# Head mixing: scores three halves behind the projection, second projection behind the back-transposes, rotations in other places of the order

### What does this kernel compute?

```python
def _L3_attn_ref(x, Wq, bq, Wk, bk, Wv, bv, Wo, bo):
    B, S, E = x.shape                      # 4, 512, 256
    H, D = (N_HEADS, HEAD_DIM)             # 16, 16
    q = (x @ Wq.T + bq).reshape(B, S, H, D)
    k = (x @ Wk.T + bk).reshape(B, S, H, D)
    v = (x @ Wv.T + bv).reshape(B, S, H, D)
    cos, sin = _rope_tables(S, D)
    q = _apply_rope(q, cos, sin)
    k = _apply_rope(k, cos, sin)
    qk = jnp.einsum('bshd,bstd->bsht', q, k) / jnp.sqrt(jnp.float32(D))
    att = jax.nn.softmax(qk, axis=-1)
    out = jnp.einsum('bsht,bstd->bshd', att, v)
    out = jnp.swapaxes(out, 1, 2).reshape(B, S, E)
    return out @ Wo.T + bo
...
x = _layernorm(x + _L3_attn_ref(x, ...), axis=-1)
x = _layernorm(x + _L3_ffn_ref(x, ...), axis=-1)
return x
```

### What was edited?

Scores of a half come three rounds behind its projection instead of two, and the output part five rounds behind instead of four. On TensorE the second projection of a round moves from between the two products with the values to the end of the round. On ScalarE the copy of the value rows is taken out of `rope`; the second rotation of a round now comes in the next round, behind the exponentials, and the first comes at the end of its round. VectorE's additions and GpSimd's loads of the values follow one round later.

```diff
--- before.py
+++ after.py
@@ -1827,21 +1827,22 @@
                 e.wait_ge(tail.pow_c, 1)
                 e.wait_ge(blank, 5)
                 for i in range(NH + 6):
+                    n0, n1, m = 2 * (i - 5), 2 * (i - 5) + 1, i - 1
                     if i == 1:
                         e.wait_ge(core.bias_loaded, bias_n)
                         e.tensor_tensor(core.X[:], core.X[:], core.bias[:].unsqueeze(1).broadcast_to([P, NT, D]),
                                         ALU.add).then_inc(bias_done, 1)
-                    for n in (2 * (i - 4), 2 * (i - 4) + 1):
+                    for n in (n0, n1):
                         if 0 <= n < NT:
                             tail.pool_rstd(n)
                         if 0 <= n - 2 < NT:
                             tail.pool_xt(n - 2)
-                    if i < NH:
-                        need(e, pv_ready, 2 * i - 2)
+                    if 0 <= m < NH:
+                        need(e, pv_ready, 2 * m - 2)
                         for j in range(2):
-                            e.wait_ge(v_out[j], 16 * (i + 1))
+                            e.wait_ge(v_out[j], 16 * (m + 1))
                         for a in range(A):
-                            e.dma_start(VB[16 * a:16 * a + 16, i % 2, :, 16 * a:16 * a + 16], src_v[i, a]).then_inc(v_in[i % 2], 16)
+                            e.dma_start(VB[16 * a:16 * a + 16, m % 2, :, 16 * a:16 * a + 16], src_v[m, a]).then_inc(v_in[m % 2], 16)
                 e.wait_ge(tail.xt_lo, NT)
 
             @block.tensor
@@ -1914,8 +1915,8 @@
                 e.wait_ge(ones_set, 1)
                 e.wait_ge(bias_lo, 1)
                 for i in range(NH + 6):
-                    t0, t1 = 2 * (i - 2), 2 * (i - 2) + 1
-                    n0, n1 = 2 * (i - 4), 2 * (i - 4) + 1
+                    t0, t1 = 2 * (i - 3), 2 * (i - 3) + 1
+                    n0, n1 = 2 * (i - 5), 2 * (i - 5) + 1
                     on = 0 <= t0 < NT
                     if on:
                         scores(t0)
@@ -1930,17 +1931,16 @@
                         turn(t0)
                         turn(t1)
                         values(t0)
+                    if 0 <= n1 < NT:
+                        output(n1)
+                    if on:
+                        values(t1)
+                        turn_back(t0)
+                        turn_back(t1)
+                    if 0 <= n1 - 2 < NT:
+                        tail.pe_transpose(n1 - 2)
                     if i < NH:
                         project(2 * i + 1)
-                    if on:
-                        values(t1)
-                    if 0 <= n1 < NT:
-                        output(n1)
-                    if 0 <= n1 - 2 < NT:
-                        tail.pe_transpose(n1 - 2)
-                    if on:
-                        turn_back(t0)
-                        turn_back(t1)
 
             @block.scalar
             def _(e):
@@ -1954,6 +1954,8 @@
                         for c in range(8):
                             mm = e.activation(r[:, c], x[:, c], ACT.Identity, scale=trig[:, f, st, c:c + 1])
                     mm.then_inc(rt_done, 1)
+
+                def value_rows(t):
                     e.wait_ge(v_ready, t + 1)
                     need(e, v_out[t % 2], 16 * (t // 2))
                     e.activation(VV[:, t % 2], v_ps[:, 0, 0:D], ACT.Copy).then_inc(v_done, 1)
@@ -1981,30 +1983,34 @@
                 e.activation(bias2[:], bias, ACT.Copy).then_inc(bias_hi, 1)
                 e.wait_ge(const_in, 16)
                 for i in range(NH + 6):
-                    t0, t1 = 2 * (i - 2), 2 * (i - 2) + 1
-                    n0, n1 = 2 * (i - 4), 2 * (i - 4) + 1
+                    t0, t1 = 2 * (i - 3), 2 * (i - 3) + 1
+                    n0, n1 = 2 * (i - 5), 2 * (i - 5) + 1
                     on = 0 <= t0 < NT
                     if on:
                         exponent(t0)
                         exponent(t1)
+                    if 1 <= i <= NH:
+                        value_rows(2 * i - 1)
+                        rope(2 * i - 1)
+                    if on:
+                        turned(t0)
+                        turned(t1)
+                        gather(t0)
+                    if 0 <= n0 - 2 < NT:
+                        tail.act_xt(n0 - 2)
+                    if on:
+                        gather(t1)
+                    if i < NH:
+                        value_rows(2 * i)
+                    if on:
+                        high(t0)
+                        high(t1)
+                    if 0 <= n1 - 2 < NT:
+                        tail.act_xt(n1 - 2)
                     if i < NH:
                         rope(2 * i)
                     if i == 0:
                         act_wo()
-                    if 0 <= n0 - 2 < NT:
-                        tail.act_xt(n0 - 2)
-                    if on:
-                        turned(t0)
-                        turned(t1)
-                        gather(t0)
-                        gather(t1)
-                    if i < NH:
-                        rope(2 * i + 1)
-                    if 0 <= n1 - 2 < NT:
-                        tail.act_xt(n1 - 2)
-                    if on:
-                        high(t0)
-                        high(t1)
 
             @block.vector
             def _(e):
@@ -2047,26 +2053,27 @@
                 e.wait_ge(bias_hi, 1)
                 e.tensor_tensor(bias2[32:33, :], bias[32:33, :], bias2[32:33, :].bitcast(F32), ALU.subtract).then_inc(bias_lo, 1)
                 for i in range(NH + 6):
-                    t0, t1 = 2 * (i - 2), 2 * (i - 2) + 1
-                    n0, n1 = 2 * (i - 4), 2 * (i - 4) + 1
+                    t0, t1 = 2 * (i - 3), 2 * (i - 3) + 1
+                    n0, n1 = 2 * (i - 5), 2 * (i - 5) + 1
                     on = 0 <= t0 < NT
                     if n0 == 0:
                         e.wait_ge(bias_done, 1)
                     if on:
                         shift(t0)
                         shift(t1)
+                    if 1 <= i <= NH:
+                        rotate(2 * i - 2)
+                    if i == 1:
+                        dve_wo()
+                    if on:
                         divide(t0)
                         divide(t1)
-                    if i < NH:
-                        rotate(2 * i)
-                    if i == 0:
-                        dve_wo()
                     if 0 <= n0 < NT:
                         tail.dve_stats(n0)
                     if 0 <= n0 - 1 < NT:
                         tail.dve_norm(n0 - 1)
-                    if i < NH:
-                        rotate(2 * i + 1)
+                    if 1 <= i <= NH:
+                        rotate(2 * i - 1)
                     if 0 <= n1 < NT:
                         tail.dve_stats(n1)
                     if 0 <= n1 - 1 < NT:
```

### What did one profiled run look like?

One profiled execution on the slowest core, in us unless ns is written; L12 is line 12 of the kernel. 1 busy time (PEld: TensorE's weight loads), 2 busy tenths in 40 slices (PEclk: granted clock), 3 DMA queues, 4 the chain that ended last, 5 costly groups with the idle time before them and its releaser, 6 DMA issues. The chain is left out here.

```text
span 1952.5 us, 29250 instructions
## 1 busy us (share of the span) xinstructions
PE 1687.0 (86%) x9846; PEld 1097.3 (56%) x9846; DVE 1312.4 (67%) x2461; ACT 910.6 (47%) x2005; POOL 462.9 (24%) x722
## 2 busy tenths in 40 slices
PE   6999999985978989999996388999889767767997
PEld 5344444444867876556664263444568545557876
DVE  4899999956656654676562758999744454455666
ACT  2577778764532423233332226677543455533221
POOL 1210000013131024752221632000312642341011
PEclk9799999997989989999998589999989879875999
DMA  6231111110000038332110245222100087621000
GB/s 199 56 99 34 35 40 33 33 65 20 1 9 1 1 120 344 60 70 66 60 61 30 89 125 133 62 57 58 46 25 1 13 84 79 66 26 63 9 17 20
DMA packets 141439, 117.66 MB, mean 60 GB/s; under 512 B 91034, under 2 KB 112554, under 8 KB 139372
## 3 DMA queue, kind: packets, MB, share of 16 engines
q1 hardware_dynamic: 129196, 92.15, 18.6%
q0 software_dynamic: 12096, 23.64, 5.0%
HBM read 74.44 MB, written 41.29 MB: 59 GB/s over the span
## 5 line engine op out<-in xcount | busy, mean ns | idle before, releaser
L628 DVE TENSOR_REDUCE l_MX_s<-l0a_SM 128x2 f32<-128x1024 f32 x256 | 303.7, 1221 | 20.8 <-PE l0a_SM L617 20.1
L694 ACT ACTIVATE l0a_PT<-l0a_ST 128x512 f32<-128x512 f32 x512 | 271.5, 602 | 92.2 <-PE l0a_ST L686 92.0
L694 ACT ACTIVATE l2a_PT<-l2a_ST 128x512 f32<-128x512 f32 x256 | 137.6, 599 | 63.4 <-PE l2a_ST L686 62.8
L628 DVE TENSOR_REDUCE l2x_MX_s<-l2a_SM 128x2 f32<-128x1024 f32 x128 | 150.6, 1219 | 18.4 <-PE l2a_SM L617 18.3
L686 PE MATMUL l0a_ST<-l_QA_s,l_KA_s 50*128 50x512 f32 x512 | 146.8, 435 | 0.6 <-ACT l0a_PT L694 0.6
L1424 PE MATMUL l1e_UG<-l1e_wall_s,l1e_XTb_s 128*128 x312 | 140.4, 593 | 0.4 <-issue 0.4
L707 PE MATMUL l0a_PV<-l0a_PT,l_VA_s 128*32 128x512 f32 x1024 | 138.1, 611 | 3.0 <-ACT l0a_PT L694 0.4
L617 PE MATMUL l0a_SM<-l_KA_s,l_QA_s 48*128 48x512 f32 x512 | 135.8, 492 | 5.3 <-DVE l_MX_s L628 4.5
L1517 DVE TENSOR_TENSOR l1e_H_s<-l1e_SU_s,l1e_UG 128x512 f32<-128x512 f32 x55 | 37.8, 687 | 123.1 <-PE l1e_UG L1424 123.1
L686 PEld LDWEIGHTS l0a_ST<-l_QA_s,l_KA_s 50*128 50x128 f32 x512 | 70.4, 190 | 76.4 <-ACT l0a_PT L694 42.1
L617 PEld LDWEIGHTS l0a_SM<-l_KA_s,l_QA_s 48*128 48x128 f32 x512 | 53.1, 191 | 90.9 <-issue 54.0
(11 more groups left out here) (497 smaller groups left out, 4375.3 us busy)
## 6 DMA issues: line engine op xcount, KB each, us to landing
l1e_wall_s<-l_w SPq DMA_DIRECT2D x8, 1536.0 KB, 18.3
l_QA_s<-l_Qs SPq DMA_DIRECT2D x64, 96.0 KB, 2.3
l_KA_s<-l_Ks SPq DMA_DIRECT2D x128, 48.0 KB
l2x_QA_s<-l_Qs SPq DMA_DIRECT2D x192, 32.0 KB, 1.8
l_gathered<-l1e_zero_s SPq DMA_DIRECT2D x1, 4992.0 KB, 17.2
l1e_Xg_s<-l_gathered SPq DMA_DIRECT2D x39, 128.0 KB, 2.1
l1c_G_s<-l_results SPq DMA_DIRECT2D x16, 256.0 KB, 5.8
l2x_KA_s<-l_Ks SPq DMA_DIRECT2D x64, 64.0 KB, 1.9
```

Source lines behind the costliest of these rows:

```text
L628: e.tensor_reduce(to, SM[:, number["max", u, i] % 2], AXX, ALU.max).then_inc(mx_done, 1)
L694: e.activation(PT[:, (u * NS + s) % 4, a, :], ST[:, n % 3, :], ACT.Exp).then_inc(exp_done, 1)
```

### How long did it take before?

| | before |
|---|---|
| median of 3 runs | 1946.23 us (1944.65 to 1956.21) |
| profiled execution | 1953.82 us, its span 1952.5 us |
| PE / DVE / ACT / POOL busy in the span | 86% / 67% / 47% / 24% |
| 1644 to 1666 us: PE, DVE, ACT, POOL busy | 15.80, 10.62, 12.19, 7.56 us of 22 |
| 1666 to 1688 us: the same | 16.30, 10.06, 12.30, 7.56 us of 22 |
| DMA share, 22 us stretches from 1578 to 1732 us | 0.69, 0.61, 0.81, 0.65, 0.61, 0.70, 0.56 |
| granted PE clock in those stretches | 0.81, 0.80, 0.90, 0.89, 0.89, 0.78, 0.69 |

### What was expected?

The stage was taken as bound by one chain per half, passed between engines. First to last scores would fall from 149.7 to 128.5 us, saving 21 us less about 1 us for a later start: 1926 us, range 1912 to 1940.

### What happened to the run time?

New time over old: 0.9861, so faster.

The kernel takes 1920.3 us (median of 4 runs, 1915.66 to 1930.46) against 1945.44 us before: a ratio of 0.9861, interval 0.9832 to 0.9890. The profiled execution took 1930.46 us with a span of 1929.2 us; it is the slowest of the four. TensorE's busy time over the span hardly moved (1678.8 us against 1687.0 us).

The account below looks back on a forecast made before the run.

Parts of the forecast that it names:

- the length of the new halves: Stage's halves with a projection beside them: each takes about 19 us where it took 22.
- the price of the start: Start of the stage: the added round only projects, fits the 10.7 us load wait, and costs about 1 us.
- The change moves both: Chain to the low parts: second-tile projection and second rotation (about 3.4 us on ACT) both leave it; half 22 to 19 us.
- The step that failed: Re-layout of one half: values end near 1679.5, low parts near 1682, projection near 1684.5; about 19 us instead of 22.
- the first term: First to last scores: five halves with a projection beside them at 19 us each, within the forecast 128.5 us.
- The stretch before: First to last scores in the kernel before: 149.7 us, from 1578.1 to about 1727.8, eight halves.
- It should fit into the 10.7 us: Start of the stage: the added projection-only round hides in the first scores' 10.7 us load wait; about 1 us later start.
- The strongest way to the other side: Rival: transfers, 0.56 to 0.81 of DMA time, keep the half's length; added round costs 10 us, 1956 us; no separate chance.

### Why the prediction held, and why its sum was wrong in two places

The prediction was 1926 us (1912 to 1940), faster by over 1% as the likeliest outcome; measured were 1920.3 us, 0.9861 of the time before. The direction and the place came out. That the size did too, 25 us saved where 20 us were forecast, owes something to luck: two terms of the sum, the length of the new halves and the price of the start, were each off by 10 to 11 us, in opposite directions.

**The main cause of the gain.** Before, TensorE stood idle for 26.7 us in front of seven groups of scores, until the low parts of the half before had been read out of the two score banks; a half took about 22 us. After the change no scores wait for a low part, and a half at the full clock takes 16.4 us, of which TensorE is busy for 15.0 us. From the first to the last scores, 151.78 us became 117.70 us. The larger part of it comes from the two moves on the chain to the low parts: with the second projection put back between the products with the values and the first rotation put back in front of the high copies, TensorE waited 17.0 us for low parts again, a half took 19.7 us, and the kernel 1943.93 us, a ratio of 0.9963. That is 3.3 of the 5.7 us by which a half became shorter; the other 2.4 us come with the rest of the new order (see below), and none with the longer distance, with which alone the kernel took 1955.99 us, 1.0042, and TensorE still waited 22.9 us for low parts.

**"The change moves both": right, but either move was enough.** The prediction named two delays, a projection between the products with the values and a rotation of about 3.4 us in front of the high copies, as if each were paid for. With the projection alone put back the kernel took 1919.97 us (0.9864), with the rotation alone put back 1919.55 us (0.9860): neither can be told from the whole change. The low parts ended 13.9 us into a half, and TensorE's own work reached to about 16.4 us; the 2.5 us between them cover most of either delay, but not both (with both put back the low parts came 19.0 to 20.6 us into a half). With either move made, the chain ends only 0.2 to 0.6 us behind TensorE's own work.

**The half was taken as 19 us and measures 16.4 us.** The step that failed laid out the new half with the old durations. It left the scores at 3.64 us, as they ran after the 4.5 us wait; without the wait they ran at 1.95 us. In the kernel before, filling that wait with products that nobody reads brought the scores to 1.96 us and the half from 22.1 to 20.7 us, the kernel to 0.9964. So about 1.4 us per half are the clock and the other 4.3 us the order. From first to last scores the forecast was 128.5 us, 10.8 us too much: 95 us for the five halves with a projection beside them, which took 88.6 us, and 33.5 us for the two without, which took 29.1 us. The error of the first term would be larger, about 13 us, if all five had taken 16.4 us; two of them took 18.2 and 21.2 us at a lower clock. The stretch before was taken as 149.7 us and is 151.78 us, because the last scores began at 1729.87 us and not at about 1727.8 us.

**"It should fit into the 10.7 us": it did not.** The added round of projection was to hide in the wait for the first load, at a price of 1 us. The first scores came 11.3 us later instead. With the longer distance alone, and every order as before, they came 10.5 us later. One piece is shown: GpSimd's 8.9 us addition of the bias to X, now ahead of the first value loads, held up VectorE's rotation of the first half's second tile for 6.77 us. With the addition a round later, the first scores came 4.9 us earlier and the kernel took 1909.55 us, 0.9805. The rest, about 6.5 us, was not tried alone, and the trace of that last run splits it in two. The loads of the first half are still issued 3.2 us later after the first projection than before: ScalarE's copy of the value rows now stands ahead of each rotation, and the first two rotations began 2.4 and 3.2 us later there (both 1.5 us later in the whole change). The other 3.3 us lie between the loads and the first scores. The value rows of the third half's first tile wait 8.76 us (9.00 us in the whole change) for a buffer whose store stands in the DMA queue behind the 16 loads of the first half, and the third half's second projection, in front of the first scores, waits for that copy. These two causes are read from the trace, not shown by a run.

**The transfers were not the bound.** The strongest way to the other side that the prediction named had the transfers keep the half at its old length, for 1956 us. The DMA share of a half rose to 0.99 with the half at 16.5 us, and no scores waited for a load. That 1956 us were measured with the distance alone is a coincidence: there the low parts held the scores back, and the order was not changed.

**What stays open.** With both moves undone the kernel is still 0.8% faster than with the distance alone (0.9963 against 1.0042). Those two differ in ScalarE's and VectorE's order: the second rotation of a round is done a round later, the copy of the value rows is taken out of the rotation, and the copies for the next stage (`act_xt`) stand in other places. None of these was tried apart. The traces show a part of what left the chain. Before, the copy of the value rows and the two copies for the next stage took 0.8 us between a rotation and the high copies, and 0.8 us more between the other rotation and the copies of the turned scores:

```profile
1685.64 0.51 ACT L1959 ACTIVATE l3a_VV_s<-l3a_v 128x256 f32<-128x256 f32 x1
...
1686.44 0.82 ACT L1977 ACTIVATE l3a_OT_hi_s<-l3a_SC 128x256 fp32r<-128x256 f32 x2
```

With both moves undone the high copies come straight behind the rotation:

```profile
1636.62 3.39 ACT L1956 ACTIVATE raw<-l3a_qk,l3a_trig_s 128x64 f32<-128x64 f32 x16
1639.78 0.78 ACT L1980 ACTIVATE l3a_OT_hi_s<-l3a_SC 128x256 fp32r<-128x256 f32 x2
```

No run made the moves without the longer distance, so whether the distance was needed at all is not known; alone it cost 0.4%. Why the clock fell in one half of the profiled execution was not found. The 2.8 us that the end of the stage gained were not looked into.

### What carries over to other kernels?

When two delays sit on one chain that must end before an engine has finished its other work, removing either may give all that the two are worth together, and the second nothing; work out where the engine's own work ends before paying for both. When a change removes a wait of TensorE, do not carry over durations measured right behind that wait. A longer pipeline distance is paid at the start of the stage, so lay out the first rounds separately: here a one-time addition of 8.9 us met a rotation that the first loads waited for, and moving it by a round brought the first scores forward by 4.9 us.

### What did the runs show of the hardware?

An addition on VectorE with both inputs in SBUF stood still while GpSimd ran one over SBUF. The rotation that takes 0.42 us undisturbed took 6.77 us, from 1563.84 to 1570.61 us, and GpSimd's operation ran from 1561.44 to 1570.33 us. In the kernel before, the same pair met at another rotation, which nothing urgent waited for:

```profile
1570.11 9.49 DVE L2017 TENSOR_TENSOR l3a_RO_s<-raw 128x256 f32<-128x256 f32 x1 [3.52 <-ACT raw L1955]
...
1570.49 8.83 POOL L1832 TENSOR_TENSOR X<-X,bias 128x4096 f32<-128x4096 f32 x1
```

Here VectorE's instruction is recorded as starting 0.38 us ahead of GpSimd's, and it still ended only when GpSimd's had. The Trainium skill, "SBUF — State Buffer", section "SBUF: two separate sides", says that the two engines share a pair of ports by an exclusive lock, held for a whole instruction by whichever takes it first, and that it concerns, among others, VectorE operations with two SBUF inputs against GpSimd operations that read SBUF. The lengths agree with it; the start order in this last pair, as the profile records it, does not.

In the kernel before, the score products of a half took 3.64 us after TensorE had been idle 4.5 us. With TensorE kept busy until 0.7 us before them, by products that nobody reads, they took 1.96 us. The granted clock of whole halves was 0.79 to 0.90 in the one case, where both levels (1.2 and 2.4 GHz) occur within a half, and mostly 1.00, the 2.4 GHz level, in the other. The Trainium skill, "TensorE: Matmul & The Clock Gate", part 1, says that the clock is throttled by default and that recent activity releases it; these rows agree. They do not cover every fall: in the changed kernel a half ran at 0.68 in which TensorE never waited longer than 1.05 us and was busy for 18.27 of 21.2 us.
